# Splitting a second quarter of x into hi and lo in the first pass, with the scaling moved to ScalarE and the lags lengthened

## The edit

Two quarters of x are split into hi and lo instead of one, so the logits of a tile take two float32 quarters and six fp32r products. The logits lag goes from 10 to 11, and the split stays at lag 9. The scaling of the exponentials goes from GpSimd to ScalarE for all tiles, one step behind a new lag for the batch's factors (19). Making a batch's weights goes one step later. On GpSimd the pow and the weights' lo go to the end of their steps. On ScalarE the order of a step is now exponential, ring copies, weights, factors, scaling, attn's hi, x's hi.

```diff
-LAG_LOGITS = 10
-LAG_EXP = 11
-LAG_PROBS = 18
-LAG_TURN = 19
-LAG_NORM = 20
-LAG_GRAM = 21
-XSPLIT = 1
+LAG_LOGITS = 11
+LAG_EXP = 12
+LAG_SCALE = 19
+LAG_PROBS = 20
+LAG_TURN = 21
+LAG_NORM = 22
+LAG_GRAM = 23
+XSPLIT = 2
...
             for s in range(STEPS):
-                b = batch_at(s, 2)
-                if b is not None:
-                    pool.wait_ge(var_e_ready, b + 1)
-                    pool.tensor_tensor(guess[:, :], var_e[:, b, :], half_neg[:, :], ALU.pow).then_inc(guess_ready, 1)
-
                 n = tile_at(s, LAG_NORM)
...
-                if b is not None:
-                    pool.wait_ge(weights_scaled, b + 1)
-                    pool.tensor_tensor(A_hl[:, b % 2, 1, :, :], ATs[:, b % 2, CH - XSPLIT:CH, :], A_hl[:, b % 2, 0, :, :],
-                                       ALU.subtract).then_inc(weights_lo, 1)
-
-                n = tile_at(s, LAG_PROBS)
-                if n is not None and n < NS - SB:
-                    q = n % SOFT
-                    pool.wait_ge(fscale_ready, n // SB + 1)
-                    pool.tensor_scalar(soft[:, q, :], soft[:, q, :], fscale[:, n // SB % 2, n % SB:n % SB + 1], 1.0, ALU.mult,
-                                       ALU.mult).then_inc(probs_ready, 1)
-
                 n = tile_at(s, LAG_XSPLIT)
...
+                b = batch_at(s, 2)
+                if b is not None:
+                    pool.wait_ge(var_e_ready, b + 1)
+                    pool.tensor_tensor(guess[:, :], var_e[:, b, :], half_neg[:, :], ALU.pow).then_inc(guess_ready, 1)
+
+                b = batch_at(s, 3)
+                if b is not None:
+                    pool.wait_ge(weights_scaled, b + 1)
+                    pool.tensor_tensor(A_hl[:, b % 2, 1, :, :], ATs[:, b % 2, CH - XSPLIT:CH, :], A_hl[:, b % 2, 0, :, :],
+                                       ALU.subtract).then_inc(weights_lo, 1)
...
# TensorE: the shift product
-                b = batch_at(s, 3)
+                b = batch_at(s, 4)
...
# ScalarE: the weights
-                b = batch_at(s, 2)
+                b = batch_at(s, 3)
...
-                n = tile_at(s, LAG_PROBS)
+                n = tile_at(s, LAG_SCALE)
                 if n is not None and n % SB == 0:
...
-                if n is not None and n >= NS - SB:
+                n = tile_at(s, LAG_PROBS)
+                if n is not None:
                     q = n % SOFT
-                    act.wait_ge(fscale_ready, B)
-                    act.wait_ge(probs_ready, n)
-                    act.activation(soft[:, q, :], soft[:, q, :], ACT.Identity, scale=fscale[:, (B - 1) % 2, n % SB:n % SB + 1])\
+                    act.wait_ge(fscale_ready, n // SB + 1)
+                    act.activation(soft[:, q, :], soft[:, q, :], ACT.Identity, scale=fscale[:, n // SB % 2, n % SB:n % SB + 1])\
                        .then_inc(probs_ready, 1)
...
# VectorE: rstd, and the batch's factors
-                b = batch_at(s, 2)
+                b = batch_at(s, 3)
                 if b is not None:
                     group_rstd(b)
-                n = tile_at(s, LAG_PROBS)
+                n = tile_at(s, LAG_SCALE)
```

## What the kernel has to compute

```python
# x: (16, 64, 64, 512) float32; 16 batches of 4096 tokens, 512 channels, K = 128
g    = group_norm(x, groups=32)                       # per batch and group of 16 channels
q    = einsum('bnc,dc->bnd', g, Wq) + bq
attn = softmax(einsum('bnc,kc->bnk', q, Mk), axis=1)  # over the tokens of a batch
attn = attn / (1e-9 + attn.sum(axis=2, keepdims=True))
o    = einsum('bnk,ck->bnc', attn, Mv) + bv
o    = (o - o.mean(axis=(0, 1))) * rsqrt(o.var(axis=(0, 1)) + 1e-5) * gamma + beta
y    = x + leaky(o + g, 0.2)
```

## Where the time went without the edit

| | |
|---|---|
| time, median of 3 | 1635.32 us (1631.23 to 1635.51) |
| profiled execution: its time, and the span | 1634.49 us, 1632.5 us |
| first pass, up to the last input tile | to about 780 us |
| second pass | from about 860 us |
| busy in 440 to 540 us: TensorE, VectorE, ScalarE, GpSimd | 100.0, 84.9, 64.8, 76.3 us of 100 |
| DMA share there, and in 860 to 1600 us | 0.63, 0.99 |
| granted TensorE clock there, and in 780 to 860 us | 1.00 and 1.00, 0.68 |

### One profiled run, no edit

The page is one execution under the profiler, slowest core; times in us unless marked ns, Lnnn a source line. Parts: engine busy times, 40 slices in busy tenths (PEclk is TensorE's granted clock), DMA queues, the critical chain, the costliest instruction groups (busy, mean ns, idle before and its releaser), DMA issues.

```text
span 1632.5 us, 27913 instructions
## 1 busy us (share of the span) xinstructions
PE 1578.8 (97%) x10008; PEld 1266.5 (78%) x10008; DVE 1227.3 (75%) x2321; ACT 943.6 (58%) x1580; POOL 902.9 (55%) x705
## 2 busy tenths in 40 slices
PE   6999999999999999999879999999999999999997
PEld 6677777777777777776558888888888888888886
DVE  6688888888888888886646767777777767776776
ACT  5666666666666666665425555555555555555554
POOL 0267777777777777778833344334433444344332
PEclk9999999999999999999859999999999999999999
DMA  9666666666666666665626999999999999999994
GB/s 349 209 211 218 225 209 211 226 212 217 216 220 209 216 224 214 212 221 200 231 84 212 390 388 389 391 390 389 394 391 391 396 388 389 399 385 391 392 393 204
DMA packets 94057, 473.42 MB, mean 290 GB/s; under 512 B 10321, under 2 KB 11361, under 8 KB 44769
## 3 DMA queue, kind: packets, MB, share of 16 engines
q1 hardware_dynamic: 93920, 471.65, 78.2%
HBM read 303.83 MB, written 167.77 MB: 289 GB/s over the span
## 4 chain that ended last, share of the span: by engine, by line
PE 93%; issue 2%; DVE 2%; POOL 1%; DMA 1%; ACT 1%; SPq 0%; POOLq 0%; DVEq 0%; ACTq 0%
PE ps L499 20%; PE ps L468 13%; PE ps L632 8%; PE ps L616 7%; PE ps L506 5%; PE ps L604 5%; PE ps L605 4%; PE ps L607 4%; PE ps L606 4%; PE ps L637 4%; PE ps L635 4%; PE ps L636 4%; PE ps L592 3%; PE ps L531 3%; PE ps L524 3%
## 5 line engine op out<-in xcount | busy, mean ns | idle before, releaser
L418 POOL TENSOR_TENSOR stage<-ring,r_bc 128x1024 f32<-128x1024 f32 x128 | 305.4, 2386 | 459.4 <-DVE ps L1035 453.6
L915 DVE BATCH_NORM_STATS2 bnst<-ring 128x6 f32<-128x512 f32 x512 | 316.0, 679 | 56.5 <-ACT ring L698 56.4
L499 PE MATMUL ps<-ring,ATs 128*128 128x512 f32 x768 | 354.0, 597 | 0.6 <-ACT soft L685 0.5
L1035 DVE TENSOR_TENSOR ps<-ps,stage 128x512 f32<-128x512 f32 x256 | 177.8, 695 | 224.3 <-PE ps L607 224.3
L774 ACT ACTIVATE ps<-ps 128x512 f32<-128x512 f32 x256 | 149.0, 582 | 315.6 <-DVE ps L1035 315.6
L1041 DVE TENSOR_TENSOR ring<-ps,ring 128x1024 f32<-128x1024 f32 x256 | 300.4, 1215 | 3.6 <-ACT ps L774 3.6
L698 ACT ACTIVATE ring<-ps 128x1024 f32<-128x1024 f32 x256 | 248.1, 1021 | 54.6 <-PE ps L468 54.2
L468 PE MATMUL ps<-ident,stage 128*128 128x128 f32 x2048 | 246.5, 274 | 10.8 <-DMA stage<-in_x_dram 9.5
L468 PEld LDWEIGHTS ps<-ident,stage 128*128 128x128 f32 x2048 | 228.3, 141 | 12.9 <-issue 5.7
L499 PEld LDWEIGHTS ps<-ring,ATs 128*128 128x128 f32 x768 | 136.0, 190 | 124.0 <-issue 122.4
L768 ACT ACTIVATE stage<-ps,Tcol,rstd 128x512 f32<-128x512 f32 x256 | 199.6, 780 | 37.8 <-PE ps L637 23.2
(11 more groups left out here) (147 smaller groups left out, 2692.0 us busy)
## 6 DMA issues: line engine op xcount, KB each, us to landing
stage<-in_x_dram SPq DMA_DIRECT2D x128, 1024.0 KB, 5.1
ring<-in_x_dram SPq DMA_DIRECT2D x128, 1024.0 KB, 9.8
out_dram<-ring SPq DMA_DIRECT2D x128, 1024.0 KB, 7.4
attn_spill<-attn SPq DMA_DIRECT2D x128, 256.0 KB, 2.2
attn<-attn_spill SPq DMA_DIRECT2D x128, 256.0 KB, 9.9
ring<-in_L_conv_Wq_dram SPq DMA_DIRECT2D x1, 1024.0 KB, 8.4
ring<-in_L_conv_Mk_dram SPq DMA_DIRECT2D x1, 256.0 KB, 5.2
ring<-in_L_conv_Mv_dram SPq DMA_DIRECT2D x1, 256.0 KB, 4.3
```

The source lines that it names most:

```text
L418: pool.tensor_tensor(xr[:, i % 2, :, :], xt, r_bc[:, b % 2, :].unsqueeze(1).to_broadcast([P, 4, CC]), ALU.mult).then_inc(xr_ready, 1)
L499: pe.matmul(bank, ATs[:, par, c, :], ring[:, n % X_SLOTS, c * ST:(c + 1) * ST], start=(c == 0), stop=False, skip_group_check=True)
L915: ins = dve.bn_stats(bnst[:, s // SB % 2, c, s % SB, :], ring[:, s % X_SLOTS, c * ST:(c + 1) * ST])
```

## Expected

The prediction took gapless TensorE to bound the first pass, except for stalls on GpSimd's weights' lo and GpSimd's back-to-back steps after the last transpose. Terms: -22 + 20 + 8 = +6 us, giving 1641 us, range 1623 to 1656.

## Timing with the edit

New time over old: 1.0045, so close to no change.

The changed kernel takes 1642.09 us (1640.14 to 1642.64, six runs); the kernel before, in all its runs by then, 1635.41 us. The ratio is 1.0045, with a 95% interval of 1.0032 to 1.0058. The profiled execution has a span of 1640.2 us, against 1632.5.

A forecast was written before the change was run, and what follows sets the result against it.

The forecast's parts named there:

- the two ends: Pipeline start and the part after the last transpose: 1 us and about 7 us more, 8 us together.
- The pace: First pass on TensorE: second split quarter saves about 0.17 us per ordinary step, 22 us in 128 steps.
- The gap: Weights' step: weights' lo ready at about 9.6 us, TensorE wants it at 8.3; 1.3 us stall per batch, about 20 us.
- The drain: After the last transpose: GpSimd's steps grow from 4.38 to about 4.85 us, up to two more tiles' additions; about 7 us more.
- The start: Beginning of the first pass: 1 us more.
- The forecast other side: Weights' step: weights' lo comes in time through engine drift and an earlier chain; only drain paid, 1621 us; chance of faster 0.27.

## Looking back

### Why the prediction was right on the sum, and where a step of it was wrong

It forecast 1641 us, as a saving of 22 us, a gap per batch of 20 us in all, and 8 us at the two ends. Measured were 1642.09 us. That the sum came within about 1 us is in part luck. Up to the ring copy of the last tile the terms come out as -17.4 us for the second split quarter, +18.2 us for the gaps and -2.8 us for the other moves, where -22, +20 and +1 were forecast; behind it the kernel lost 9.6 us, where 7 were. The errors of up to 5 us cancel.

**The main cause.** The second split quarter does save time on TensorE, and the place of the pow takes it back. Put behind the doubled x_lo on GpSimd, the pow ends 1.4 us after VectorE is ready for it; `rstd`, the weights' hi and lo and VectorE's later work are late in turn, and each batch loses 1.09 us on TensorE, of the 1.21 us that the quarter saves. With the pow alone back at the front of GpSimd's step the kernel took 1626.8 us, 15.3 us less than the changed kernel and 0.46% less than the kernel before, and 0.29 us of gap were left in a batch; with the weights' lo moved ahead of x_lo as well, none was, and the kernel took 1622.4 us. With the same late pow but one split quarter, and so an x_lo of 1.29 us ahead of it, VectorE waited at most 0.2 us for it, no gap stood in a batch and the kernel took 1636.1 us: it is the place behind the doubled x_lo that costs.

**The pace: right, slightly too large.** An ordinary step was to become 0.17 us shorter. The ring copies are 5.78 us apart instead of 5.93, and a batch without gaps takes 47.51 instead of 48.72 us, 0.15 us a step: 19 us in 128 steps rather than 22. Between the kernel with one split quarter and the one with two and no gaps, the last tile's copy moved by 17.4 us (743.7 and 726.2). GpSimd's work in an ordinary step came to 4.96 us (1.28, 1.29 and 2.40), less than the 5.2 forecast, and had room in 5.78 us.

**The gap: right in size, wrong in what ends it.** The weights' lo was to be ready 9.6 us after the logits of the weights' step began, and 1.3 us late. It was ready at 9.37 us (431.95 less 422.58), TensorE wanted it at 8.47 us, and a steady batch lost 1.09 us. In all the gaps cost 18.2 us up to the last tile's copy (744.5 less 726.2 in the kernel with both instructions moved) rather than 20: 4.0 us up to the 25th tile, where VectorE waited 2.25 us for the first pow, and 1.09 us in each batch from there. A part of the 4.0 us is the clock: in 40 to 50 us TensorE was busy for 6.8 of 10 us, and in 50 to 60 us its granted clock was 0.89, some of it at the lower level (1.2 of 1.2 and 2.4 GHz), with float32 weight loads 0.85 us apart (50.01 and 50.86) instead of 0.43; in the kernel with both moved it was busy for 8.75 us and the clock stayed at 1.00.

The prediction named the source, the pow behind the doubled x_lo. Its step that failed is that the weights' lo, last in GpSimd's queue, is the only thing late. With that instruction put ahead of x_lo it came in time, and the kernel still took 1641.0 us: the exponential of the next tile was late by as much. VectorE had waited 1.45 us for the pow, and its 8-element product a few instructions on then ran for 2.36 us, until x_lo ended; with the pow in front as well that product took 0.23 us, and the gap was gone. How much of it is the wait and how much the product stays open. The prediction followed one branch of the chain and not the other one from the same source. For the total this made little difference, as the two branches run side by side; for whoever mends the kernel it says that the pow has to move, and that moving the weights' lo alone wins 1.1 us.

**The drain: right in direction, too small.** GpSimd's step behind the last transpose was forecast at 4.85 us and is 4.84. The whole part from the last tile's copy on was to lose about 7 us and lost 9.6. The last x_lo starts 52.7 us behind that copy instead of 48.7, which is the longer step; from there to the last of GpSimd's additions it takes 37.5 us instead of 31.8. This second piece is the one that was sized too small: 105 of the 128 additions have begun at the last tile's copy, instead of 107, and the two more take 2.46 us each. With one split quarter and all the moves the part lost 4.4 us; the other 5.2 us came with the second quarter, and 2.5 us of them went when the pow was put in front. TensorE waits 3.54 us for the weights' lo in this part, but that isn't what costs: with the weights' lo ahead of x_lo the wait was gone and the part still took 895.1 us. From the last addition to the second pass it is 21.7 us in both kernels, and the second pass takes 783.8 and 783.9 us, so nothing is lost there.

**The start: right for the first tiles, wrong in sign up to the last one.** It was to lose 1 us. With the moves alone the first eight tiles took 1.4 us longer than before, and yet the last tile was copied 2.8 us earlier; all of that was won by the 25th tile. The longer lags putting work behind the input stream instead of in front of it would do this; no run has the lags alone. Both ends together cost 1.7 us of span in that kernel, and its time, 1636.14 us, is not to be told from that of the kernel before (ratio 1.0006, 0.9996 to 1.0015).

**The forecast other side** was that the weights' lo comes in time and 1621 us result, which lies below the low end of the stated range, 1623 us. The condition named was not enough by itself (1641.0 us); together with the early pow the kernel took 1622.4 us.

### What to carry to other kernels

When an engine's instruction grows, look at what stands behind it in its queue: a 1 us operation on four columns, moved behind a 2.4 us one, cost 0.79 us of the 1.21 us a batch that splitting a quarter had saved, and together with the weights' lo at the end of the queue 1.09 us. A late source has more than one branch; before a queue is reordered, follow each engine that waits for the source, as moving the last link of one branch may only show the other. The head and the tail of a software pipeline are one sum: with the moves alone one side of the last tile won 2.8 us and the other lost 4.4 us, and only the total of 1.7 us counts.

### What the runs showed of the hardware that was not expected

VectorE's product of two 8-element SBUF tiles lasts as long as GpSimd lets it. It took 0.16 us with GpSimd idle (the last batch of the kernel before); its median was 0.92 us in the kernel before, 1.66 us in the changed one and 2.36 us with the weights' lo moved ahead of x_lo, in the steady batches ending just behind GpSimd's x_lo: in the last of these kernels it started at 428.57 and ended at 430.93, and x_lo ran from 428.52 to 430.91. Operations of VectorE with one SBUF tile as input were not held up: in the changed kernel the shift of eight maxima took 0.22 us in the middle of a GpSimd subtraction (427.74, with GpSimd busy from 427.66 to 428.93), and the statistics took 2.46 us in all kernels. The Trainium skill states the rule in "SBUF — State Buffer", section "Who interferes with whom": a VectorE instruction with two SBUF inputs contends with a GpSimd instruction that reads SBUF, since its second input comes through the shared read interface; the lock on the shared ports is exclusive, and the order of issue decides who is held up. This case's traces agree: the product, started 0.05 us behind x_lo, ended 0.02 us behind it.

GpSimd's time for a subtraction went from 1.29 us for 512 columns to 2.40 us for 1024, and the pow on four columns took 1.01 to 1.05 us in every run, so its place in the queue mattered and its size did not.
